# Spreading the end work of an attention and int8 block over VectorE's steps, and moving one chunk to the last group

## What was changed

The first batch's chunks 0 to 2 keep their place in the groups of the second batch (from step 26 of the group before, in place of 28), chunk 3 goes to steps 2 to 19 of the last group and through `ps_max`. For chunks 0 to 2, the end work that VectorE did in five blocks for each half (residual with moments, norm, quantise, moments, norm) is cut into fifteen parts, each of one or two instructions, one part a step; the two halves start together and are staggered by their tables. The chunks of the last group keep blocks, with the two tiles' projections in two steps instead of one. Chunk 7 takes the buffers of chunk 4. The account of `quota` is told of the fifteen parts.

```diff
@@ -100,31 +100,41 @@
     ENDS = B * CHUNKS
     HALF = CH // 2
     TPH = HALF // P
-    SOON = 4
+    SOON = 3
     SOON_HALVES = 2 * SOON
-    SLOT = [0, 1, 0, 1, 2, 3, 0, 1]
+    SLOT = [0, 1, 0, 1, 2, 3, 0, 2]
     SLOTS = 4
     ALL = GROUPS * NS
     LAST_GROUP = (GROUPS - 1) * NS
-    SOON_START = [NS * (GROUPS // B - 1 + m) + 28 for m in range(SOON)]
-    CHUNK_START = SOON_START + [LAST_GROUP + k for k in (15, 23, 35, 36)]
-    PROJECT_START = [at + 2 * s for at in SOON_START for s in range(2)]
-    HALF_START = [at + 18 * s for at in SOON_START for s in range(2)] + \
-        [LAST_GROUP + k for k in (15, 18, 23, 26, 35, 37)] + [ALL + 1, ALL + 2]
-    SOON_CHUNK_DUE = dict(sums_in=-17, sums_back=-14, load=-8, outputs=-3)
+    SOON_START = [NS * (GROUPS // B - 1 + m) + 26 for m in range(SOON)]
+    CHUNK_START = SOON_START + [LAST_GROUP + k for k in (2, 15, 24, 35, 38)]
+    HALF_START = [at for at in SOON_START for s in range(2)] + \
+        [LAST_GROUP + k for k in (2, 5, 15, 17, 24, 26, 35, 37)] + [ALL + 1, ALL + 2]
+    SOON_CHUNK_DUE = dict(sums_in=-17, sums_back=-14, load=-7, outputs=-2)
     CHUNK_DUE = dict(sums_in=-9, sums_back=-7, load=-6, outputs=-2)
-    SOON_DUE = dict(residual=5, rstd1=6, norm1=7, quantise=8, to_int=9, turn=10, product=12, residual2=13, moments2=14,
-                    rstd2=15, norm2=16, store=17)
-    DUE = dict(project0=0, project1=0, residual=1, rstd1=2, norm1=3, quantise=3, to_int=5, turn=6, take=6, product=7,
-               scale=8, residual2=9, moments2=10, rstd2=11, norm2=12, store=13)
-    DONE_AT = max(HALF_START) + max(DUE.values())
+
+    def steps_of(**at):
+
+        return dict(residual=at["mean"], stats1_0=at["mean"] + at["gap"], stats1_1=at["mean"] + 2 * at["gap"],
+                    aggr1=at["mean"] + 3 * at["gap"], norm1_0=at["norm"], norm1_1=at["norm"] + at["gap"],
+                    amax=at["norm"] + 2 * at["gap"], lscale=at["norm"] + 3 * at["gap"], qscale=at["norm"] + 4 * at["gap"],
+                    round=at["norm"] + 5 * at["gap"], stats2_0=at["mean2"], stats2_1=at["mean2"] + at["gap"],
+                    aggr2=at["mean2"] + 2 * at["gap"], norm2_0=at["norm2"], norm2_1=at["norm2"] + at["gap"])
+
+    SOON_DUE = [dict(steps_of(mean=3, norm=8, mean2=25, norm2=29, gap=1), project0=0, project1=1, rstd1=7, to_int=14, turn=15,
+                     product=17, residual2=18, rstd2=28, store=31),
+                dict(steps_of(mean=14, norm=19, mean2=31, norm2=35, gap=1), project0=2, project1=3, rstd1=18, to_int=25, turn=26,
+                     product=28, residual2=29, rstd2=34, store=37)]
+    LATE_DUE = dict(steps_of(mean=2, norm=4, mean2=11, norm2=13, gap=0), project0=0, project1=1, rstd1=3, to_int=6, turn=7,
+                    take=7, product=8, scale=9, residual2=10, rstd2=12, store=14)
+    LAST_DUE = dict(steps_of(mean=1, norm=3, mean2=10, norm2=12, gap=0), rstd1=2, to_int=5, turn=6, take=6, product=7, scale=8,
+                    residual2=9, rstd2=11, store=13)
+    DUE = [SOON_DUE[e % 2] if e < SOON_HALVES else LATE_DUE if e < 2 * ENDS - 2 else LAST_DUE for e in range(2 * ENDS)]
+    DONE_AT = max(HALF_START[e] + max(DUE[e].values()) for e in range(2 * ENDS))
 
     def due(k, part):
 
-        first = PROJECT_START if part in ("project0", "project1") else HALF_START
-        soon = {"project0": 0, "project1": 1, **SOON_DUE}
-        return [e for e in range(SOON_HALVES) if part in soon and first[e] + soon[part] == k] + \
-            [e for e in range(SOON_HALVES, 2 * ENDS) if part in DUE and HALF_START[e] + DUE[part] == k]
+        return [e for e in range(2 * ENDS) if part in DUE[e] and HALF_START[e] + DUE[e][part] == k]
 
     def chunks_due(k, part):
 
@@ -140,7 +150,8 @@
     LOAD, READ, READ_FROM = 256, 2.5, 340
 
     PE_END = dict(project0=2048, project1=2048, product=1024, turn=800)
-    DVE_END = dict(residual=4700, norm1=2200, quantise=5800, moments2=2900, norm2=2200)
+    DVE_END = dict(residual=1650, stats1_0=1000, stats1_1=1000, aggr1=850, norm1_0=1060, norm1_1=1060, amax=1630, lscale=850,
+                   qscale=1700, round=1060, stats2_0=1000, stats2_1=1000, aggr2=850, norm2_0=1060, norm2_1=1060)
 
     def quota(stream, g):
 
@@ VectorE
-                def moments_of(src, e, which):
...
+                def stats_of(src, e, which, t):
+                    at = e % 2 * TPH + t
+                    dve.bn_stats(stats[:, SLOT[e // 2], which, at, :], src[:, at, :]).then_inc(e_stat[which], 1)
+
+                def moments_of(e, which):
+                    z = SLOT[e // 2]
                     dve.wait_ge(e_stat[which], TPH * (e + 1))
-                    for t in range(t0, t0 + TPH):
+                    for t in range(e % 2 * TPH, e % 2 * TPH + TPH):
                         dve.bn_aggr(moments[:, z, which, t, :], stats[:, z, which, t, :]).then_inc(e_mom[which], 1)
 
-                def norm(dst, src, e, which):
...
+                def norm(dst, src, e, which, t):
+                    z, at = SLOT[e // 2], e % 2 * TPH + t
                     dve.wait_ge(e_rstd[which], 2 * (e + 1))
...
-                def quantise(e):
...
+                def largest(e):
...
+                def scales(e):
...
+                def scaled(e):
...
+                def rounded(e):
...
@@ end_parts of VectorE
-                    for e in due(k, "norm2"):
-                        norm(work(e // 2), hid(e // 2), e, 1)
-                    for e in due(k, "moments2"):
-                        dve.wait_ge(e_res2, e + 1)
-                        moments_of(hid(e // 2), e, 1)
+                    for t in range(TPH):
+                        for e in due(k, f"norm2_{t}"):
+                            norm(work(e // 2), hid(e // 2), e, 1, t)
+                    for t in range(TPH):
+                        for e in due(k, f"stats2_{t}"):
+                            dve.wait_ge(e_res2, e + 1)
+                            stats_of(hid(e // 2), e, 1, t)
+                    for e in due(k, "aggr2"):
+                        moments_of(e, 1)
...
-                    for e in due(k, "norm1"):
-                        norm(hid(e // 2), work(e // 2), e, 0)
-                    for e in due(k, "quantise"):
-                        quantise(e)
+                    for t in range(TPH):
+                        for e in due(k, f"norm1_{t}"):
+                            norm(hid(e // 2), work(e // 2), e, 0, t)
+                    for e in due(k, "amax"):
+                        largest(e)
+                    for e in due(k, "lscale"):
+                        scales(e)
+                    for e in due(k, "qscale"):
+                        scaled(e)
+                    for e in due(k, "round"):
+                        rounded(e)
                     for e in due(k, "residual"):
...
                         dve.tensor_tensor(half_of(work(m), s), y, half_of(work(m), s), ALU.add).then_inc(e_res, 1)
-                        dve.wait_ge(e_res, e + 1)
-                        moments_of(work(m), e, 0)
+                    for t in range(TPH):
+                        for e in due(k, f"stats1_{t}"):
+                            dve.wait_ge(e_res, e + 1)
+                            stats_of(work(e // 2), e, 0, t)
+                    for e in due(k, "aggr1"):
+                        moments_of(e, 0)
```

More of the change, by code:

```diff
@@ L1087, in group @@
                         end_parts(NS * g + k)
-                def moments_of(src, e, which):
-                    z, t0 = SLOT[e // 2], e % 2 * TPH
-                    for t in range(t0, t0 + TPH):
-                        dve.bn_stats(stats[:, z, which, t, :], src[:, t, :]).then_inc(e_stat[which], 1)
+                def stats_of(src, e, which, t):
+                    at = e % 2 * TPH + t
+                    dve.bn_stats(stats[:, SLOT[e // 2], which, at, :], src[:, at, :]).then_inc(e_stat[which], 1)
@@ L1100, in norm @@
                     dve.wait_ge(e_rstd[which], 2 * (e + 1))
-                    for t in range(t0, t0 + TPH):
-                        dve.tensor_scalar(dst[:, t, :], src[:, t, :], moments[:, z, which, t, 0:1], rstd[:, z, which, t:t + 1],
-                                          ALU.subtract, ALU.mult).then_inc(e_norm[which], 1)
-                def quantise(e):
+                    dve.tensor_scalar(dst[:, at, :], src[:, at, :], moments[:, z, which, at, 0:1], rstd[:, z, which, at:at + 1],
+                                      ALU.subtract, ALU.mult).then_inc(e_norm[which], 1)
@@ L1107, in quantise @@
+                rows_of = lambda e: slice(e % 2 * TPH, e % 2 * TPH + TPH)
+                def largest(e):
                     m, s = divmod(e, 2)
-                    z, t0, q0 = SLOT[m], s * TPH, QSTEPS * e
-                    rows = slice(t0, t0 + TPH)
                     dve.wait_ge(e_norm[0], TPH * (e + 1))
-                    dve.tensor_reduce(amax3[:, z, rows], half_of(hid(m), s), AX.X, ALU.max, apply_absolute_value=True)\
-                        .then_inc(e_q, 1)
```

(20 more changed lines are left out.)

## What the kernel has to compute

```python
def attn(x, Wq, Wk, Wv, Wo):            # causal, softmax over keys
    Q, K, V = (heads(einsum('btm,nm->btn', x, W)) for W in (Wq, Wk, Wv))
    O = flash_attention(Q, K, V, BLOCK, 1 / sqrt(16))
    return einsum('btm,nm->btn', tokens(O), Wo)

def ffn(lhs, rhs):                      # int8 by row of lhs and column of rhs
    lhs_scale, rhs_scale = absmax(lhs, 2) / 127, absmax(rhs, 0) / 127
    q_lhs = clip(round(lhs / lhs_scale), -127, 127)
    q_rhs = clip(round(rhs / rhs_scale), -127, 127)
    return (q_lhs @ q_rhs) * lhs_scale * rhs_scale

x = layernorm(x + attn(x, Wq, Wk, Wv, Wo))
x = layernorm(x + ffn(x, rhs))
```

## Baseline

| | |
|---|---|
| median of 3 executions | 1047.58 us (1045.76 to 1048.17) |
| the profiled execution | 1044.34 us, span 1042.6 us |
| PE (TensorE matmul) busy | 950.5 us, 91% |
| DVE (VectorE) busy | 800.3 us, 77% |
| ACT (ScalarE) busy | 720.2 us, 69% |
| POOL (GpSimd) busy | 273.1 us, 26% |
| chain that ended last | PE 63%, DVE 19%, ACT 10% |

### Its profile

The page is one execution under the profiler, slowest core; times in us unless marked ns, Lnnn a source line. Parts: engine busy times, 40 slices in busy tenths (PEclk is TensorE's granted clock), DMA queues, the critical chain, the costliest instruction groups (busy, mean ns, idle before and its releaser), DMA issues.

```text
span 1042.6 us, 35502 instructions
## 1 busy us (share of the span) xinstructions
PE 950.5 (91%) x15412; PEld 471.0 (45%) x15412; DVE 800.3 (77%) x1067; ACT 720.2 (69%) x1502; POOL 273.1 (26%) x447
## 2 busy tenths in 40 slices
PE   8899999999999999999999999899988999888872
PEld 5555545444544554455444454444444444333331
DVE  4588888887888787879877898688867898436457
ACT  3434367887878788878777776777676776787811
POOL 4333432102201211120213131423023220425414
PEclk9999999999999999999999999999999999999965
DMA  5556430003200320033003220213013310032501
GB/s 171 163 174 195 146 101 11 8 3 75 69 9 2 89 55 9 15 93 96 14 5 99 54 78 3 80 48 102 8 33 84 88 31 2 19 85 69 147 11 41
DMA packets 71840, 67.38 MB, mean 65 GB/s; under 512 B 15112, under 2 KB 65608, under 8 KB 71684
## 3 DMA queue, kind: packets, MB, share of 16 engines
q1 hardware_dynamic: 71684, 65.10, 22.6%
HBM read 43.25 MB, written 21.35 MB: 62 GB/s over the span
## 4 chain that ended last, share of the span: by engine, by line
PE 63%; DVE 19%; ACT 10%; issue 3%; POOL 2%; DMA 1%; SPq 0%; POOLq 0%; DVEq 0%; ACTq 0%
PE ps_acc L696 17%; PE ps_max L652 16%; PE ps_score L652 15%; DVE block_max L991 13%; ACT PR L922 9%; PE ps_score L575 4%; PE ps_score L582 2%; PE ps_max L650 2%; PE ps_score L767 2%; PE ps_max L670 1%; PE ps_max L767 1%; ACT accS L912 1%; PE ps_max L817 1%; DVE stats L1092 1%; DVE end_slots L1102 1%
## 5 line engine op out<-in xcount | busy, mean ns | idle before, releaser
L991 DVE TENSOR_REDUCE block_max<-ps_max 128x2 f32<-128x1024 f32 (+3 forms) x640 | 652.1, 1059 | 142.5 <-PE ps_max L652 75.8
L922 ACT ACTIVATE PR<-ps_score 128x512 f32<-128x512 f32 (+3 forms) x1280 | 618.6, 542 | 169.2 <-PE ps_score L652 150.6
L652 PE MATMUL ps_score<-QS,KS 99*32 99x512 bf16 (+3 forms) x5120 | 420.5, 349 | 33.2 <-ACT PR L922 27.4
L652 PE MATMUL ps_max<-KS,QS 96*32 96x512 bf16 (+3 forms) x4544 | 327.7, 349 | 18.2 <-DVE block_max L991 16.1
L696 PE MATMUL ps_acc<-PR,VG 128*32 128x512 f32 (+3 forms) x2560 | 297.8, 533 | 0.0
L652 PEld LDWEIGHTS ps_score<-QS,KS 99*32 99x32 bf16 x5120 | 152.1, 95 | 233.7 <-ACT PR L922 135.7
L652 PEld LDWEIGHTS ps_max<-KS,QS 96*32 96x32 bf16 x4544 | 125.3, 96 | 158.7 <-DVE block_max L991 81.8
L1209 POOL TENSOR_SCALAR_AFFINE_SELECT PR<-PR 128x512 f32<-128x512 f32 x128 | 81.7, 639 | 253.7 <-ACT PR L922 253.6
L670 PE MATMUL ps_max<-mask_q,ident_b 128*32 128x128 bf16 (+3 forms) x1808 | 96.6, 200 | 0.0
L696 PEld LDWEIGHTS ps_acc<-PR,VG 128*32 128x32 f32 x2560 | 79.6, 110 | 30.0 <-issue 1.1
L1217 POOL CAST max_parts<-neg_max 16x128 bf16<-16x128 f32 (+1 forms) x30 | 8.6, 287 | 220.9 <-ACT neg_max L907 219.5
(11 more groups left out here) (115 smaller groups left out, 529.2 us busy)
## 6 DMA issues: line engine op xcount, KB each, us to landing
QS<-qparts SPq DMA_DIRECT2D x192, 64.0 KB, 2.3
KS<-kparts SPq DMA_DIRECT2D x192, 64.0 KB, 2.4
qparts<-end_slots SPq DMA_DIRECT2D x16, 384.0 KB, 3.8
kparts<-end_slots SPq DMA_DIRECT2D x16, 384.0 KB, 3.1
PR<-in_L_attn_x SPq DMA_DIRECT2D x8, 512.0 KB, 4.5
heads_out<-accS SPq DMA_DIRECT2D x124, 32.0 KB
end_slots<-in_L_attn_x SPq DMA_DIRECT2D x6, 512.0 KB, 8.0
out_y<-end_slots SPq DMA_DIRECT2D x12, 256.0 KB, 2.2
```

The source lines that it names most:

```text
L652: m = pe.matmul(bank[t * QW:t * QW + QW, 0:w], stack[:, t * QW:t * QW + QW], moving, start=True, stop=stop)
L922: act.activation(PR[:, k % 4, j, 0:w], ps_score[:, bank_of(use), 0:w], ACT.Exp, scale=SCALE).then_inc(s_exp, 1)
L991: dve.tensor_reduce(block_max[:, h * PAIR:h * PAIR + PAIR, i, b], ps_max[:, slot_at:slot_at + PAIR, 0:w], AX.X, ALU.max).then_inc(s_reduce ...
```

## A guess before measuring

In groups four to seven PE and VectorE were taken to set the pace in turn, tied by two buffers of block maxima. Terms -15, -6, +4 and +1.5 sum to -15.5: 1032 us, range 1017 to 1046.

## Measured

Change in run time: -2.3%.

The changed kernel takes 1022.91 us (median of 4, 1021.34 to 1026.12) against 1047.88 us before: ratio 0.9765, 95% interval 0.9731 to 0.9798, 25 us faster. Its profiled execution took 1021.34 us, span 1019.3 us. The prediction, 1032 us with 1017 to 1046, has the right sign and holds the time.

The account below looks back on a forecast made before the run.

Parts of the forecast that it names:

- set the pace in turn: Groups four to seven: PE and VectorE set the kernel's pace in turn, tied by the two buffers of the block maxima.
- a chunk cost 15 us a group: Groups with end work: a chunk costs about 15 us, at most 7 TensorE's own work, the other 8 waiting.
- the 8 us of waiting: Groups with end work: 4 to 6 of the 8 us come back in each of three groups, -15 us.
- The named cause of the waiting: VectorE sits in order behind GpSimd's second residual (18.7 us idle) while ScalarE stands 16.7 us behind the rounding.
- six or seven steps of slack: Groups four to seven: single VectorE instructions between the maxima, with six or seven steps of slack for GpSimd.
- Taking half a chunk out of the seventh group: Seventh group: half of the fourth chunk's VectorE work and its projections leave, -6 us.
- The price in the last group: Last group: the moved chunk adds about 6 us of TensorE work, part hidden behind ScalarE, +4; later residual +1.5.
- the residual's term: Chunk six's second-half residual comes a step later; the last chunk's 8.49 us partial projection waits for it, +1.5 us.
- The strongest way to the other side: Waits come from VectorE's load: spreading returns only 3 us, last group pays 9, 1052 us; slower overall had chance 0.14.

## Review

### Why the prediction was right, and where it was wrong

Some words first. A group is 40 steps of attention for four heads; an item is one reduction of block maxima, which VectorE makes from scores that TensorE wrote into one of two PSUM buffers; the end work of a chunk of 512 tokens stands between the items on VectorE, and a plain group has none.

The kernel became 25 us faster (0.9765, 0.9731 to 0.9798) because VectorE's end work in the second batch's groups was cut into small parts with later steps (dues) for all engines, and the items were placed evenly, to suit those parts. These need each other. With the cutting and the later dues but the items where they stood before, the kernel took 1045.57 us (0.9981, its interval reaches 1.0002). With only the even placing put into the old kernel it took 1043.45 us (0.9956). With the even placing and the later dues, but the end work in blocks again, it took 1031.51 us (0.9856). With all three, and the fourth chunk left in its old groups instead of moved to the last one, it took 1024.77 us (0.9785).

In the fifth and sixth group, where that move plays no part, the two groups together took 228.6 us before, 224.8 with the even placing, 218.5 with the later dues as well, and 212.4 when the blocks were also cut: 3.8, 6.3 and 6.1 us in this order. (The last figure is of the kernel with the fourth chunk in its old groups; the changed kernel's 214.4 holds the 1.5 us of a fall of the granted clock to 0.50 from 550 to 553 us.) What TensorE and VectorE wait for each other's items in these groups and the seventh goes the same way: 60, 58, 45 and, in the changed kernel, 32 us, and 61 in the changed kernel with the old placing. The second step also starts the chunks two steps earlier and sets VectorE's work on their halves 6 to 11 steps apart instead of 18. In another order the shares differ: taken away last, the placing is worth 13.7 us (226.1 against 212.4).

- That TensorE and VectorE set the pace in turn, tied by two buffers of maxima, held. VectorE was busy 87 of 107 us in groups with end work and is now busy 94; TensorE's waits for reduced items fell from 13.1 us (in 330) to 2.3 (in 310).
- That a chunk cost 15 us a group, of which at most 7 were TensorE's own work and 8 waiting, fits. The sixth group now takes 106.6 us against 99.8 for a plain one: what remains is 6.8 us. Of the 8 us of waiting the prediction gave back 4 to 6 a group; 6.5 and 7.8 came back in the fifth and sixth, the 6.5 in spite of the clock's fall. That is the first term that was too small.
- The named cause of the waiting failed. The prediction took VectorE's 18.7 us behind GpSimd's second residual and ScalarE's 16.7 us behind the rounding as waits of these groups. Both were totals up to the end of the run, most of them in the last group and the tail. From 560 to 890 us VectorE waited 4.9 us for GpSimd and ScalarE 3.0 us for the rounding, while VectorE waited 47 us for TensorE's items. The slack does count (the later dues brought about 3 us a group), but not by those sums. The six or seven steps of slack that the prediction gave GpSimd's second residual are there for the first half of a chunk (seven); in the second half VectorE follows two steps behind it.
- The placing of the items isn't in the prediction at all, although the diff changes its account. So the forecast of a gain came true in part by a cause that it did not name. Putting the old placing back costs 22.7 us, the blocks 8.6 us, the fourth chunk in its old groups about 2 us, which its interval doesn't tell from nothing.
- Taking half a chunk out of the seventh group was put at 6 us beside 4 to 6 for the spreading there; the group lost 14.6 us. Moved in the old kernel, with nothing spread, the chunk took 11.1 us from it. This group has the most items (88, the others 80), and half a chunk cost more there than half of another group's 15 us. This is the second term that was too small.
- The price in the last group was put at 4 us for the moved chunk and 1.5 for a residual that comes a step later; it is 7.6 (113.7 against 106.1). In the kernel after, the partial projection of the last chunk starts behind a wait of 5.5 us for that residual, where it was 2.6, and takes 9.24 us instead of 8.49: the granted clock had fallen to 0.50 during the wait, at about 970 us, where before it fell at about 998, when the projection had run for 0.9 us. By these rows the residual's term came to about 3.6 us instead of 1.5. Wait and projection are as long (5.5 and 9.24) with the fourth chunk in its old groups. The chain after, with a tile's projection of the end work, the residual and the partial projection:

```profile
902.20 0.87 PE ps_max L778 x16
...
972.24 0.61 DVE end_slots L1199
972.98 9.24 PE ps_max L828 x16
```

- The strongest way to the other side, that the waits came from VectorE's load and not from its bursts, was refuted: VectorE does the same work and is busy 94 of 107 us. Its own terms, 3 us back and 9 paid, taken as totals make about 1054 us rather than the 1052 that it names.

What stays open: why the later dues bring as much as they do beyond two waits (VectorE's 4.3 us for GpSimd's second residual and ScalarE's 5.2 us for the rounding, with only the even placing), which are no longer seen with them, was not taken apart; start, stagger and slack were changed together. Not run were the later dues with the old placing and blocks, and blocks at the later dues with a placing worked out for them.

### What to carry to other kernels

Where two engines pass work through two buffers, the work interleaved on one of them and the placing of the items have to fit each other. Here small parts at later steps with the old placing gave about 2 us, the even placing with old blocks about 4, and both together 23; blocks at the later steps with the even placing, and one chunk moved, gave about 16. Where one table feeds a planner, a change to the table is also a change to the plan: print both plans and test each half. Read idle sums in the stretch that a change touches; totals to the end of a run carry the tail's waits.

### What the runs showed of the hardware

Some short VectorE instructions took longer once they were spread. The rounding of half a chunk took 428 ns in the kernel before and 683 ns after, in the same groups (560 to 870 us); the scaling went from 350 to 506 ns. One such rounding, kernel after, beside GpSimd's mask that begins 10 ns before it:

```profile
573.93 0.63 POOL L1243 TENSOR_SCALAR_AFFINE_SELECT PR<-PR 128x512 f32<-128x512 f32 x1
573.94 0.90 DVE L1142 TENSOR_SCALAR end_slots<-end_slots 128x512 f32<-128x512 f32 x1
```

The Trainium skill ("SBUF — State Buffer", section "Who interferes with whom") says that a VectorE instruction in a two-port mode, which `tensor_scalar` can enter, shares a pair of ports with GpSimd, and that whichever issues second is held until the first is done. The traces agree in both orders. Where no mask ran beside it, the rounding took 0.43 us (589.28 us, kernel before). Behind a mask it ended 0.28 us after the mask: above, and again with chunk 3 in its old groups, where the same rounding began 0.22 us behind the mask and took 0.69 us. In the kernel before a rounding began 0.07 us ahead of a mask (656.15 us): the rounding took 0.43 us and the mask 0.85, where the median of all masks is 0.63. No run was made for this; the orders came about by themselves.

The front, which is the same in all kernels, differs by up to 8 us between profiled executions: the end of the first group was marked at 243.0 us in one and at 251.0 us in another. The granted clock was lower there in the slower one, kernel after first, then the changed kernel with the old placing:

```profile
50.00:100.00 50.00, 48.74 (x219) 28.76 (x218) 43.19 (x49) 18.88 (x34) 19.32 (x17) 1.00 0.63 190
```

```profile
50.00:100.00 50.00, 47.16 (x203) 28.28 (x204) 38.92 (x44) 16.28 (x30) 17.68 (x16) 0.93 0.59 174
```

Plain groups behind it agree within about 0.2 us. Lengths of groups therefore told these kernels apart better than whole spans, once the short falls of the clock inside them were known.
